# Deformable sampling with its four window arrays stored channel-major

### Which function is being tuned?

```python
def corner(yi, xi):
    valid = ((yi >= 0) & (yi < H) & (xi >= 0) & (xi < W)).astype(x.dtype)
    idx = (jnp.clip(yi, 0, H - 1) * W + jnp.clip(xi, 0, W - 1)).astype(jnp.int32)
    idxb = jnp.broadcast_to(idx.reshape(B, DG, 1, K * H * W), (B, DG, cpg, K * H * W))
    v = jnp.take_along_axis(xf, idxb, axis=3).reshape(B, DG, cpg, K, H, W)
    return (v, valid)
...
val = (v00 * w00 + v01 * w01 + v10 * w10 + v11 * w11) * mask[:, :, None]
wr = w.reshape(w.shape[0], DG, cpg, K)
return jnp.einsum('bgckhw,ogck->bohw', val, wr) + b[None, :, None, None]
```

### Which lines change?

The table Fwin, the 176 columns of a contraction's result, the product GM and the operand of the sum are ordered channel by window instead of window by channel; the one-hot is broadcast over channels from the outside.

```diff
@@ sb
-        Fwin = sb("Fwin", [WK, DG, WINS, CPG])
+        Fwin = sb("Fwin", [WK, DG, CPG, WINS])
...
-        raw = {"kv": work[:, 0:2 * C * TAPS], "w1": Fwin[:].rearrange("p g w c -> p (g w c)")[:, 0:TAPS * C],
+        raw = {"kv": work[:, 0:2 * C * TAPS], "w1": Fwin[:].rearrange("p g c w -> p (g c w)")[:, 0:TAPS * C],
@@ weight_jobs
-                jobs.append((src, Fwin[:, :, ws[0]:ws[-1] + 1, :].rearrange("p g w c -> p w g c"), None,
+                jobs.append((src, Fwin[:, :, :, ws[0]:ws[-1] + 1].rearrange("p g c w -> p w g c"), None,
@@ contract
-                           Fwin[:, s // TAPS, :, :].rearrange("p w c -> p (w c)"), start=True, stop=True)
+                           Fwin[:, s // TAPS, :, :].rearrange("p c w -> p (c w)"), start=True, stop=True)
@@ window_sum
                 V.tensor_reduce(
                     val[par][:, CH * CPG * c:CH * CPG * (c + 1)].rearrange("p (s c) -> p s c", s=CH),
-                    GM[c % 2].rearrange("p (s w c) -> p s c w", s=CH, w=WINS), AX.X,
+                    GM[c % 2].rearrange("p (s c w) -> p s c w", s=CH, w=WINS), AX.X,
                     ALU.add).then_inc(S["summed"], 1)
@@ tile
                     V.tensor_tensor(
-                        GM[c % 2].rearrange("p (s w c) -> p s w c", s=CH, w=WINS),
+                        GM[c % 2].rearrange("p (s c w) -> p s c w", s=CH, w=WINS),
                         ps[:, 3 * (c % 2):3 * (c % 2) + 3, :].rearrange("p b (s n) -> p (b s) n", s=2)
-                        [:, :, 0:WINS * CPG].rearrange("p s (w c) -> p s w c", w=WINS),
-                        oh3[:, CH * c:CH * c + CH, :].unsqueeze(3).broadcast_to([C, CH, WINS, CPG]),
+                        [:, :, 0:WINS * CPG].rearrange("p s (c w) -> p s c w", w=WINS),
+                        oh3[:, CH * c:CH * c + CH, :].unsqueeze(2).broadcast_to([C, CH, CPG, WINS]),
                         ALU.mult).then_inc(S["g_used"], 1)
```

### What did one profiled run look like?

The page is one execution under the profiler, slowest core; times in us unless marked ns, Lnnn a source line. Parts: engine busy times, 40 slices in busy tenths (PEclk is TensorE's granted clock), DMA queues, the critical chain, the costliest instruction groups (busy, mean ns, idle before and its releaser), DMA issues. The chain is left out here.

```text
span 1415.0 us, 34124 instructions; the slowest of 8 cores (1382.0 to 1415.0 us)
## 1 busy us (share of the span) xinstructions
PE 1199.2 (85%) x14848; PEld 1012.9 (72%) x14848; DVE 910.0 (64%) x1364; ACT 436.9 (31%) x839; POOL 524.5 (37%) x455
## 2 busy tenths in 40 slices
PE   1967979999987999999999996797768988898886
PEld 0534768888776888888888883454767887888885
DVE  6846776686776111112333338655599999999996
ACT  2144755575556200001100001000144444454431
POOL 2333767662100600001000007652366566656641
PEclk9989997797898999999999998898979999999997
DMA  9589666767763100000000000000000000000000
GB/s 247 132 148 214 134 132 120 119 132 132 120 123 144 35 2 3 2 3 3 3 2 3 2 3 1 0 0 0 1 0 1 1 1 6 1 1 1 6 1 6
DMA packets 69375, 70.29 MB, mean 50 GB/s; under 512 B 21280, under 2 KB 64752, under 8 KB 68585
## 3 DMA queue, kind: packets, MB, share of 16 engines
q1 hardware_dynamic: 53369, 57.49, 19.2%
q0 software_dynamic: 4208, 5.87, 2.7%
q10 hardware_dynamic: 11648, 4.74, 1.6%
HBM read 59.85 MB, written 12.50 MB: 51 GB/s over the span
## 5 line engine op out<-in xcount | busy, mean ns | idle before, releaser
L1236 PE MATMUL ps<-pad,w1T 128*64 128x96 f32 x6840 | 326.3, 249 | 34.0 <-DVE pad L1573 33.9
L1236 PEld LDWEIGHTS ps<-pad,w1T 128*64 128x64 f32 x6840 | 290.6, 136 | 68.8 <-DVE pad L1573 67.0
L1354 PE MATMUL ps<-Fwin,pad 128*128 128x176 f32 x1296 | 231.9, 326 | 43.2 <-DVE wcmT L1773 18.3
L1354 PEld LDWEIGHTS ps<-Fwin,pad 128*128 128x128 f32 x1296 | 200.7, 196 | 61.2 <-DVE wcmT L1773 22.9
L1573 DVE SCALAR_TENSOR_TENSOR pad<-ps,pad 128x96 f32<-128x96 f32 x190 | 48.9, 257 | 283.8 <-PE ps L1236 283.8
L761 POOL TENSOR_TENSOR pad<-pad 128x768 f32<-128x768 f32 x108 | 160.4, 1486 | 134.9 <-PE ps L1339 114.4
L677 POOL TENSOR_TENSOR work<-pad 128x392 f32<-128x392 f32 (+1 forms) x52 | 72.4, 1424 | 195.2 <-DVE pad L1439 195.2
L1030 ACT ACTIVATE pad<-ps 128x384 f32<-128x384 f32 x216 | 94.5, 488 | 130.6 <-PE ps L1339 130.2
L1339 PE MATMUL ps<-cst,pad 128*128 128x128 f32 x693 | 100.1, 281 | 15.2 <-DVE pad L1751 7.9
L1509 DVE TENSOR_REDUCE pad<-ps 128x8 f32<-128x968 f32 x72 | 83.9, 1166 | 42.7 <-PE ps L1149 42.2
L1174 PE MATMUL ps<-pad 121*64 121x17 f32 x2304 | 90.0, 221 | 18.2 <-issue 9.2
(11 more groups left out here) (234 smaller groups left out, 1802.3 us busy)
## 6 DMA issues: line engine op xcount, KB each, us to landing
pad<-qparts SPq DMA_DIRECT2D x72, 192.0 KB, 7.3
pad<-values SPq DMA_DIRECT2D x144, 64.3 KB
qparts<-work SPq DMA_DIRECT2D x12, 576.0 KB, 3.7
XG<-in_x SPq DMA_DIRECT2D x4, 1152.0 KB, 12.7
XG<-in_x SPq DMA_DIRECT2D x12, 384.0 KB, 10.0
work<-in_L_conv_feat_s SPq DMA_DIRECT2D x1, 4096.0 KB
work<-kparts SPq DMA_DIRECT2D x36, 108.0 KB, 5.2
pad<-in_qmask POOLq DMA_DIRECT2D x12, 264.0 KB, 5.8
```

Source lines behind the costliest of these rows:

```text
L1236: m = mm(ps[o, bank, 0:W], w1T[:, t, o], rows[:, src, t:t + W], start=False, stop=(t == 8))
L1354: i = mm(ps[:, 3 * (c % 2) + j // 2, 256 * (j % 2):256 * (j % 2) + WINS * CPG], PTS[(2 * c + j // 3) % 4][0:WK, 128 * (j % 3):128 * (j % 3 ...
```

### How long did it take before?

| | |
|---|---|
| time, median of 3 | 1411.55 us (1406.34 to 1413.06) |
| profiled execution: time, span | 1416.81 us, 1415.0 us |
| busy over the span: PE, DVE, ACT, POOL | 85%, 64%, 31%, 37% |
| mean granted TensorE clock, core 0 | 0.930 |
| first product of the sampling, start | 1046.1 us |
| last sum of the sampling, end | 1404.5 us |
| busy from 1090 to 1360 us: PE, DVE, ACT, POOL | 239.99, 266.96, 129.52, 164.92 of 270 us |
| L1773 product, each | 1,243 to 1,267 ns, 108 times |
| L1751 sum over windows, each | 1,908 to 2,011 ns, 108 times |

### Faster or slower?

The kernel now needs 4.0% less time.

The changed kernel took 1356.04 us (median of 4 runs) against 1411.12 us (4 runs). The ratio is 0.9603, 95% interval 0.955 to 0.9656: 4% faster, about 56 us. The ratio takes fast executions alone, so two of the four above (1434.75 us, one die at a granted clock of 0.86, and 1353.92 us) are in the median but not in it, and two more (1357.41 and 1355.81 us) are in it but not in the median.

A forecast was written before the change was run, and what follows sets the result against it. VectorE bounds the stage before; after, VectorE and TensorE need about the same. At 34.4 us a tile, nine tiles take 310 us, 48 us less; 1411 - 48 + 6 (lower clock) = 1369 us, range 1350 to 1398.

The forecast's parts named there:

- What paces the stage before: Sampling stage before the change: VectorE sets the pace, 12 x 3.2 + 2.0 = 40 us a tile, 358 us in all.
- The sum at the contiguous rate, 1.27 us: VectorE's sum over windows: 1,056 elements at the 1.2 ns of the attention's contiguous reduce, 1.27 us instead of 1,971 ns.
- the 96 short results: Rival for VectorE's sum: each short result costs, not distance (805 ns in all); with a slower multiply 1422 us; slower: 0.04.
- The product unchanged, 1.25 us: VectorE's multiply in each chunk keeps its 1,056 elements and stays at 1.25 us.
- TensorE caps the gain at 32.4 us a tile: Sampling stage after: TensorE needs 12 x 2.45 + 3.0 = 32.4 us a tile, close to VectorE's 32 us.
- 1 us a tile for hand-overs: Sampling stage after: VectorE and TensorE need about the same, extras fall in different chunks; 1 us a tile added.
- A lower granted clock gives back 6 to 10 us: Sampling stage after: denser TensorE lowers the granted clock from 0.97 to 0.94, giving back some 6 to 10 us.
- the clock terms: Sampling stage: TensorE's tile 33.4 instead of 32.4 us at clock 0.97, and 6 us more for 0.94.

### Why was the prediction right, and where it missed?

The forecast was 1369 us (range 1350 to 1398); the change brought 1356 us, faster by 4%. The main cause of the outcome: VectorE's sum over windows read its eleven numbers 64 bytes apart, and VectorE set the pace of the last 358 us. Side by side the sum takes 1.24 instead of 1.97 us, 108 times. With that read alone changed in the kernel before, the kernel took 1351.1 us (0.958 of before); with that read alone put back in the changed kernel it took 1411.4 us (1.000).

- **What paces the stage before** (VectorE, 40 us a tile): right. TensorE waited for VectorE's products, and the stage was 358 us on every core, 39.8 us a tile. The single durations add up to 12 x 3.23 + 2.0 = 40.7 us; a chunk repeated every 3.18 us, as neighbouring records overlap a little.
- **The sum at the contiguous rate, 1.27 us:** right, 1.24 us measured. It was inferred from another reduce that reads PSUM; reads 2, 3, 4 and 16 floats apart took 1.24, 1.60, 2.09 and 1.97 us, so the distance is shown to be the cause and not the 96 short results, which were there in all of them. The forecast's price for those results, 805 ns, compared 1,056 elements with 968; at equal counts it would be 1971 - 1272 = 699 ns.
- **The product unchanged, 1.25 us:** right, 1.25 to 1.26 us.
- **TensorE caps the gain at 32.4 us a tile:** right. With only five of the eleven windows summed, 65 us less work for VectorE on top of the change, the stage only fell to 288.8 us, 32.1 us a tile, with TensorE busy 200.0 of 200 us. Of the 78.8 us that the change cut from the sums, 59.7 us left the stage, 8.7 us became idle time of VectorE (its waits for TensorE grew from 1.0 to 10.0 us), and 10.4 us went into the one-hot builds.
- **1 us a tile for hand-overs:** right in size, (298.6 - 288.8) / 9 = 1.1 us, in part by luck, since a good part of it is an event that the forecast did not name: the one-hot build, two SBUF inputs, now mostly starts just behind GpSimd's multiply, and takes 1.56 instead of 0.98 us on average (median 1.68 instead of 0.73 us). In the trace after, 14 of the 18 builds took 1.61 us or more, and each of the seven times that TensorE stood idle for 0.81 us follows a build of 1.84 or 1.85 us: 5.7 of the 9.8 us. No run changed this meeting alone. It was visible before the change: five builds had already taken 1.72 to 1.74 us, 0.17 to 0.19 us behind the same multiply.
- **A lower granted clock gives back 6 to 10 us:** wrong, and this is the step that failed. The forecast took TensorE's tile at a clock of 0.97 (1 us a tile, 9 us) and then expected 0.94 since TensorE would be denser (6 us more); it had no row for the second. From 1090 to 1290 us of the stage the granted clock was 1.00 on all eight cores after the change. Before the change it was 0.97 to 1.00 from core to core, and on the profiled core, at 0.97, each loss stood right behind a long wait, not in dense work. Timeline of the kernel before, TensorE at two of its long waits, the second with the two instructions that it waited for:

```profile
1195.67 2.06 PE L1354 MATMUL ps<-Fwin,pad 128*128 128x176 f32 x12 [2.00 <-DVE wcmT L1773]
...
1233.07 1.72 DVE L1759 TENSOR_TENSOR wcmT<-work,cst 128x396 f32<-128x396 f32 x1
...
1234.71 1.25 DVE L1773 TENSOR_TENSOR wcmT<-ps,wcmT 128x1056 f32<-128x1056 f32 x1
...
1236.01 3.73 PE L1354 MATMUL ps<-Fwin,pad 128*128 128x176 f32 x12 [1.97 <-DVE wcmT L1773]
```

In the last line twelve contraction records took 3.73 instead of 1.96 us right behind 1.97 us of idle time, about the rate of the lower of the two clock levels (1.2 instead of 2.4 GHz). From 1090 to 1290 us this core has three such slow groups (3.40, 3.73 and 3.23 us), each behind a wait of 1.97 to 2.00 us; its other contraction groups run at the full rate. After the change TensorE's longest wait in that stretch is 0.81 us and no group is slow. So a busier TensorE did not lose clock here.

Such a wait does not always bring it: behind the 2.00 us in the first line above the group took 2.06 us, and core 2 of the same execution had five waits of 1.96 to 1.99 us, a slow group behind none of them and a clock of 1.00. With reads 4 floats apart TensorE waited up to 1.9 us on the profiled core, was busy only 170 of 200 us and still had 1.00, while two other cores of that execution had 0.95. What decides is open. The lower clock cost the stage before nothing that can be seen, since VectorE set the pace: 357.9 us on core 2 at 1.00, 358.5 us on the profiled core at 0.97. Without the clock terms the forecast's own terms give a stage of (32.4 + 1) x 9 = 301 us, against 298.6 measured, and a time of 1411 - 57 = 1354 us, against 1356.

### What carries over to other kernels?

Let a float32 sum on VectorE that reads SBUF advance by at most 8 bytes a read in its innermost walk: 1,056 elements took 1.24 us at 4 or 8 bytes, 1.60 at 12 and 1.97 to 2.09 at 16 and 64. Other VectorE instructions were not tried. When the layouts upstream are free, as table and matmul columns are here, give them the order that the last reader wants; it cost nothing in the product, and under 2 us in the copies that fill the table. Then price the next engine and the shared instructions before summing up the gain: 79 us cut from VectorE became 60 us.

### What did the runs show of the hardware that was not expected?

- The price of a strided SBUF read in a VectorE sum was no higher at 64 bytes (1.97 us) than at 16 (2.09 us), but slightly lower; 8 bytes (1.24 us) cost nothing.
- On the profiled cores the granted clock rose from 0.97 to 1.00 as TensorE went from 177 to 196 busy us of 200. The half-rate groups of that stretch before stood only behind waits of 2 us, but other waits of 2 us had none behind them.
- A VectorE instruction with two SBUF inputs took 0.56 us when free and up to 1.85 us when GpSimd's multiply started just ahead of it. With the shorter sum the two starts fell together more often (14 of 18 builds took 1.61 us or more, instead of 5), and 10 of the saved 79 us went into an instruction that the change does not touch.
